# A transformer-like block on one core: the image is fetched behind the tokens, one root serves q and k, and gate products, turns and the last pair are placed anew

**Profile.** One profiled execution on the slowest core, in us unless ns is written; L12 is line 12 of the kernel. 1 busy time (PEld: TensorE's weight loads), 2 busy tenths in 40 slices (PEclk: granted clock), 3 DMA queues, 4 the chain that ended last, 5 costly groups with the idle time before them and its releaser, 6 DMA issues.

```text
span 147.1 us, 1897 instructions
## 1 busy us (share of the span) xinstructions
PE 133.6 (91%) x602; PEld 93.2 (63%) x605; DVE 114.8 (78%) x332; ACT 79.1 (54%) x116; POOL 30.0 (20%) x47
## 2 busy tenths in 40 slices
PE   6938899999989899998599999999999999999980
PEld 2313486446666376755346888787787878889950
DVE  3993950699998784999985945999998796978783
ACT  2111404495960613519816995766757767676630
POOL 8277320469920001008600000000000000000000
PEclk9996995999999999999959999999999999999997
DMA  4999500000000000000000999800110010001001
GB/s 140 260 230 216 104 0 0 4 0 0 0 0 0 2 7 0 0 0 0 0 0 10 286 247 253 217 4 0 52 50 4 0 42 8 0 0 47 3 4 50
DMA packets 4233, 8.24 MB, mean 56 GB/s; under 512 B 1950, under 2 KB 3310, under 8 KB 4128
## 3 DMA queue, kind: packets, MB, share of 16 engines
q1 hardware_dynamic: 3822, 7.68, 21.3%
q10 hardware_dynamic: 402, 0.45, 1.3%
HBM read 7.17 MB, written 0.96 MB: 55 GB/s over the span
## 4 chain that ended last, share of the span: by engine, by line
PE 63%; DVE 23%; DMA 6%; issue 3%; ACT 2%; ACTq 1%; DVEq 0%
PE psum L916 14%; PE psum L917 13%; PE psum L920 13%; PE psum L967 7%; DMA cst<-consts 6%; DVE qkc L672 4%; PE psum L1127 3%; PE psum L913 3%; PE psum L936 3%; DVE vc L684 2%; PE psum L929 2%; DVE stats L757 2%; DVE pooled L628 2%; DVE xnt L606 1%; PE psum L1063 1%
## 5 line engine op out<-in xcount | busy, mean ns | idle before, releaser
L855 DVE TENSOR_TENSOR h_lo<-hf,h_hi 128x960 fp32r<-128x960 f32 (+1 forms) x26 | 28.8, 1109 | 10.8 <-ACT hf L504 9.8
L503 ACT ACTIVATE h_hi<-psum 128x960 fp32r<-128x960 f32 (+1 forms) x26 | 24.3, 935 | 17.3 <-PE psum L920 17.3
L504 ACT ACTIVATE hf<-psum 128x960 f32<-128x960 f32 (+1 forms) x30 | 27.9, 931 | 1.6 <-PE psum L920 1.6
L916 PE MATMUL psum<-xn_hi,w_hi 97*128 97x480 f32 (+1 forms) x60 | 24.4, 407 | 0.1
L920 PE MATMUL psum<-xn_lo,w_hi 97*128 97x480 f32 (+1 forms) x60 | 22.4, 373 | 0.0
L917 PE MATMUL psum<-xn_hi,w_lo 97*128 97x480 f32 (+1 forms) x60 | 22.3, 372 | 0.0
L916 PE MATMUL psum<-h_hi,w_hi 128*96 128x480 f32 (+1 forms) x52 | 19.4, 373 | 0.6 <-DVE h_lo L855 0.6
L917 PE MATMUL psum<-h_hi,w_lo 128*96 128x480 f32 (+1 forms) x52 | 19.2, 369 | 0.0
L920 PE MATMUL psum<-h_lo,w_hi 128*96 128x480 f32 (+1 forms) x52 | 19.1, 368 | 0.0
L628 DVE TENSOR_REDUCE pooled<-psum 96x120 f32<-96x480 f32 (+1 forms) x15 | 9.2, 631 | 9.3 <-PE psum L967 9.3
L967 PE MATMUL psum<-xn,pars 97*96 97x480 f32 (+1 forms) x30 | 14.2, 620 | 0.6 <-ACT xn L399 0.6
(11 more groups left out here) (152 smaller groups left out, 190.4 us busy)
## 6 DMA issues: line engine op xcount, KB each, us to landing
gb<-gates SPq DMA_DIRECT2D x4, 720.0 KB, 8.4
xs<-x SPq DMA_DIRECT2D x1, 900.0 KB, 10.5
out<-xs SPq DMA_DIRECT2D x5, 180.0 KB, 2.0
xn<-gates SPq DMA_DIRECT2D x1, 720.0 KB, 15.0
w1s<-w SPq DMA_DIRECT2D x1, 576.0 KB
w2s<-w SPq DMA_DIRECT2D x1, 576.0 KB, 13.7
xte<-xt SPq DMA_DIRECT2D x2, 270.0 KB, 6.7
xte<-xt SPq DMA_DIRECT2D x2, 180.0 KB, 3.6
```

The lines of the kernel that those rows point to most:

```text
L503: act.activation(pair_of(h_hi, n), src, ACT.Gelu)
L504: act.activation(pair_of(hf, n), src, ACT.Gelu).then_inc(gelu_done, 1)
L855: dve.tensor_tensor(pair_of(h_lo, n), pair_of(hf, n), pair_of(h_hi, n).bitcast(F32), ALU.subtract).then_inc(h_split, 1)
L916: pe.matmul(o, w_h, m_h, start=start, stop=False)
```

**Timings so far.**

| | before |
|---|---|
| time, median of 2 runs | 150.78 us (149.31 to 152.25) |
| profiled execution: its own time, and its span | 148.84 us, 147.1 us |
| busy: PE / DVE / ACT / POOL | 133.6 / 114.8 / 79.1 / 30.0 us |
| chain that ended last: PE / DVE / DMA / issue | 63% / 23% / 6% / 3% |
| longest waits of PE: for `cst`, for `xn_lo`, for `idle_b` | 3.0 / 1.8 / 1.2 us |
| mean granted PE clock, 0-11.4 / 11.4-20 / 20-30 us | 1.00 / 0.80 / 0.83 |
| the same, 60-73 / 73-83 / 83-95 us | 1.00 / 0.83 / 1.00 |
| DVE busy, 60-73 / 73-83 / 83-95 / 95-110 / 110-135 us | 12.48 / 7.81 / 8.22 / 14.79 / 20.16 us |
| `gb` transfers: count, size, median from issue to landing | 4, 720 KB each, 8.4 us |

**Reference program.**

```python
def _L0_conv_ref(x, ...):               # x: layer norm over the channels
    qkv = einsum('bchw,oc->bohw', x, w_qkv) + b_qkv
    qkv = qkv.reshape(b, 3*c, 24, 2, 24, 2).max(axis=(3, 5))
    qkv = depthwise_conv_3x3(qkv, w_dw) + b_dw
    q, k, v = split(qkv, 3, axis=1)     # 8 heads of 12 channels x 576 pixels
    q = q / clip(norm(q, axis=-1), 1e-12)
    k = k / clip(norm(k, axis=-1), 1e-12)
    attn = einsum('bhcn,bhdn->bhcd', q, k) * temperature
    out = sum(topk_softmax(attn, kk) @ v * a for kk, a in ((6, a1), (8, a2), (9, a3), (9, a4)))
    out = repeat2x2(gelu(out))
    return einsum('bchw,oc->bohw', out, w_proj) + b_proj

def _L0_ffn_ref(x, ...):                # x: layer norm over the channels
    probs = softmax(x @ gate_w + gate_b)
    masked = probs * top2_mask(probs)
    masked = masked / (sum(masked) + 1e-9)
    h = gelu(einsum('bsd,edh->ebsh', x, w1) + b1)   # 4 experts, 96 -> 384
    y = einsum('ebsh,ehd->ebsd', h, w2) + b2
    return einsum('bse,ebsd->bsd', masked, y)

x = x + _L0_conv_ref(_ln_c(x))
x = x + _L0_ffn_ref(_ln_t(x))           # over tokens = pixels
```

**Modification.**

`x` is issued once the second piece of tokens is there. PE runs the first projections before the gate's weight products, which get a bank of their own. Of the gate's 20 products with x, 12 stay early, and the others come as 3, 2 and 3 at three places (they were 8 at one). Idle matmuls are fewer. K's late half is squared by ACT out of PSUM and evicted by DVE; the copy of Q's first turned half goes from DVE to ACT. One `rsqrt` covers q and k. In the second part, blocks 1 to 4 share their normalisation otherwise between engines, `turn2(1)`, `turn2(2)` come behind `second(2)` instead of `first(3)`, `turn2(3)` and `turn2(4)` at n = 9 and 11 instead of 4 and 6, the gates' turn at n = 7 instead of 5, and residual adds and `low2` with them. The last pair is done in two halves.

```diff
-QK_TURNS = {Q: (1, 2), K: (0, 5)}
-XG_FIRST = 12
+QK_TURNS = {Q: (1, 2), K: (0, 0)}
+XG_CUTS = (0, 12, 15, 17, NT)
-IDLE_START = 18
+IDLE_START = 16
 def owner2(k):
-    return (0, 1, 2, 0)[k % PH]
+    return ((0, 1, 2, 0) if k < 2 * PH else (1, 2, 1, 2) if k < 3 * PH else (0, 1, 2, 2))[k % PH]
...
                 sp.dma_start(xte[:, a * C:b * C], xt[:, a * C:b * C]).then_inc(xt_in[i], 16)
+            sp.wait_ge(xt_in[1], 16)
             sp.dma_start(xs[:, :], x).then_inc(x_in, 16)
...
             turn_copy(K, 0, 1)
-            k_evict(1)
             act.wait_ge(q_squared, 1)
-            k_square(1)
+            act.wait_ge(kconv_done, 2)
+            act.activation(half(sqj, 1), bank(5, cols=HP), ACT.Square, bias=conv_bias(K),
+                           accum_out=ssq[:, 2:3]).then_inc(k_squared, 1)
+            turn_copy(Q, 0, 2)
             turn_copy(Q, 1, 3)
             turn_copy(K, 1, 4)
             act.wait_ge(nmax_done, 1)
-            act.activation(ex[:, :], sc[:, :], ACT.Exp, scale=rn["r"][:, 0:1], bias=nbias[:, 0:1]).then_inc(exp_done, 1)
+            act.activation(ex[:, :], sc[:, :], ACT.Exp, bias=nmax[:, 0:1]).then_inc(exp_done, 1)
...
+            def last_gelus(n):
+                act.wait_ge(l2_done, 2 * (n - HB + 1))
+                for j in range(2):
+                    act.wait_ge(last_l1, j + 1)
+                    src = two_banks(n % 2 * 2, n // NPAIR)[:, j]
+                    act.activation(pair_of(h_hi, n)[:, j], src, ACT.Gelu)
+                    act.activation(pair_of(hf, n)[:, j], src, ACT.Gelu).then_inc(last_gelu, 1)
...
-            gelu(2)
+            gelu(3)
+            keep(0)
+            act.wait_ge(gs_done, 1)
+            act.activation(gth[:, :], gs[:, :], ACT.Tanh, scale=0.5).then_inc(tanh_done, 1)
+            gelu(4)
+            keep(1)
             take2(1)
             take2(2)
...
             gelu(7)
             keep(3)
-            for n in range(8, NB * NPAIR):
+            act.wait_ge(gate_turned, 1)
+            act.activation(gate_t[:, :], bank(7, NT * E, BPX), ACT.Copy).then_inc(gate_copied, 1)
+            gelu(8)
+            gelu(9)
+            take2(3)
+            gelu(10)
+            gelu(11)
+            take2(4)
+            for n in range(12, NB * NPAIR - 1):
                 gelu(n)
+            last_gelus(NB * NPAIR - 1)
...
-            dve.wait_ge(qkt_done, 2)
-            dve.tensor_copy(half(qkt, 0), bank(QK_TURNS[Q][0], cols=HP)).then_inc(qt_copied, 1)
             dve.wait_ge(k_squared, 2)
+            dve.tensor_scalar(half(qkc, 1, PIX), bank(5, cols=HP), pars[0:C, P_BDW + K:P_BDW + K + 1], None,
+                              ALU.add).then_inc(k_late, 1)
             need(mark(dve.tensor_tensor(ssq[:, 1:2], ssq[:, 1:2], ssq[:, 2:3], ALU.add)))
-            for _ in rsqrt(rn, slice(1, 2), C, ssq[:, 1:2], S_GUARD, ALU.max):
+            dve.wait_ge(q_squared, 1)
+            for _ in rsqrt(rn, slice(0, 2), C, ssq[:, 0:2], S_GUARD, ALU.max, rk_done):
                 pass
-            dve.tensor_copy(rkc[:, :], rn["r"][:, 1:2]).then_inc(rk_done, 1)
+            n = mark(dve.tensor_tensor(rqt[:, :], rn["r"][:, 0:1], pars[0:C, P_TEMP:P_TEMP + 1], ALU.mult))
...
-            low2(1)
-            low2(2)
             dve.wait_ge(tanh_done, 1)
...
+            split(4)
+            low2(1)
+            split(5)
+            low2(2)
-            split(4)
-            low2(3)
-            add_residual(0)
-            split(5)
-            for c in range(1, NB):
+            for c in range(2):
                 add_residual(c)
             for n in range(NPAIR, last + 1):
                 c, p = divmod(n, NPAIR)
-                split(n)
+                if n == last:
+                    last_splits(n)
+                else:
+                    split(n)
                 if n == 6:
+                    add_residual(2)
+                    add_residual(3)
+                if n == 7:
+                    add_residual(4)
+                if n == 9:
+                    low2(3)
+                if n == 11:
                     low2(4)
...
             idle(2, 0)
-            pe.wait_ge(cst_in, 16)
             pe.wait_ge(par_in, 32)
-            pe.matmul(bank(4, cols=E, at=NT * E), cst[0:C, K_CEN:K_CEN + C], pars[0:C, P_GATE:P_GATE + E], ...)
             for n in range(3):
                 project_qkv(n)
             turn(1)
-            pe.wait_ge(g1_copied, 1)
-            pe.matmul(bank(4, rows=C1, cols=E, at=NT * E), pars[0:C, P_PN:P_PN + C1], g1[:, :], ...)
+            pe.wait_ge(cst_in, 16)
+            pe.matmul(bank(4, cols=E, at=NT * E), cst[0:C, K_CEN:K_CEN + C], pars[0:C, P_GATE:P_GATE + E], ...)
             for n in range(3, 6):
                 project_qkv(n)
-            pe.wait_ge(g2_copied, 1)
+            pe.wait_ge(g1_copied, 1)
+            pe.matmul(bank(5, rows=C1, cols=E), pars[0:C, P_PN:P_PN + C1], g1[:, :], ...)
+            idle(2, 3)
             pe.wait_ge(x_in, 16)
-            x_scores(0, XG_FIRST)
-            pe.wait_ge(xn_ready, 2)
+            x_scores(0)
             idle(2, 3)
             turn(2)
-            idle(2, 5)
+            pe.wait_ge(g2_copied, 1)
             turn(3)
...
             ins.then_inc(score_done, 1)
-            v_convolve(0)
             pe.wait_ge(rk_done, 1)
             pe.matmul(bank(6, cols=C), ...).then_inc(spread_done, 1)
-            for t in range(1, 9):
+            for t in range(9):
                 v_convolve(t)
             pe.transpose(bank(3, cols=C, at=128), att_blk[:, :], ident[0:C, 0:C]).then_inc(att_turned, 1)
-            idle(2, 2)
+            x_scores(1)
             pe.matmul(bank(0, cols=HP), att_t[:, :], half(vc, 0), start=True, stop=True).then_inc(av_done, 1)
-            idle(2, 2)
+            x_scores(2)
             project(0).then_inc(x2p_done, 1)
-            x_scores(XG_FIRST, NT).then_inc(xg_done, 1)
             pe.wait_ge(v_tap, 8)
             pe.matmul(bank(1, cols=HP), att_t[:, :], half(vc, 1), start=True, stop=True).then_inc(av_done, 1)
-            idle(3, 2)
+            x_scores(3).then_inc(xg_done, 1)
+            idle(2, 2)
...
-            idle(5, 2)
+            idle(2, 2)
             turn2(0)
...
                 first(n)
-                if n == 3:
+                if n >= LAG:
+                    second(n - LAG)
+                if n == 4:
                     turn2(1)
                     turn2(2)
-                if n == 4:
-                    turn2(3)
-                if n == 5:
+                if n == 7:
                     pe.wait_ge(gate_done, 1)
                     pe.transpose(bank(7, NT * E, BPX), gate[:, :], ident[0:BPX, 0:BPX]).then_inc(gate_turned, 1)
-                if n == 6:
+                if n == 9:
+                    turn2(3)
+                if n == 11:
                     turn2(4)
-                if n >= LAG:
-                    second(n - LAG)
```

More of the change, by code:

```diff
@@ L71 @@
 S_GUARD = S_EPS2 + NT
-S_END = S_GUARD + 1
+S_END = S_GUARD + 2
 LN1_GROUPS = (0, PH, 2 * PH, NT)
@@ L165, in build @@
         vc = sb("vc", [C, PIX])
-        nbias = sb("nbias", [C, 1])
+        rqt = sb("rqt", [C, 1])
         warm = sb("warm", [C, 1])
@@ L170, in build @@
         rn = {n: sb("rn_" + n, [C, 2]) for n in ("v", "nv", "s", "t", "u", "y", "z", "w", "r")}
-        rkc = sb("rkc", [C, 1])
         aw = sb("aw", [C, NK])
@@ L220, in build @@
         vconv_done, v_half = sem("vconv_done"), sem("v_half")
-        kconv_done, k_ready, q_first, q_tap, v_first, v_tap = (
-            sem(n) for n in ("kconv_done", "k_ready", "q_first", "q_tap", "v_first", "v_tap"))
+        kconv_done, k_ready, k_late, q_first, q_tap, v_first, v_tap = (
+            sem(n) for n in ("kconv_done", "k_ready", "k_late", "q_first", "q_tap", "v_first", "v_tap"))
         aw_copied, aw_set = sem("aw_copied"), sem("aw_set")
@@ L225, in build @@
             sem(n) for n in ("q_squared", "k_squared", "rk_done", "spread_done"))
-        qkt_done, qkt_copied, qt_copied, score_done = (
-            sem(n) for n in ("qkt_done", "qkt_copied", "qt_copied", "score_done"))
+        qkt_done, qkt_copied, score_done = sem("qkt_done"), sem("qkt_copied"), sem("score_done")
         nmax_done, exp_done, att_ready, att_turned, att_copied = (
@@ L241, in build @@
         l1_done, gelu_done, h_split, l2_done = (sem(n) for n in ("l1_done", "gelu_done", "h_split", "l2_done"))
+        last_l1, last_gelu, last_split = sem("last_l1"), sem("last_gelu"), sem("last_split")
         y0_done, kept_gated, y_gated = sem("y0_done"), sem("kept_gated"), sem("y_gated")
@@ L407, in _ @@
             take(0)
-            act.wait_ge(g1_done, 1)
-            act.activation(g1[:, :], bank(4, cols=E, at=NT * E), ACT.Copy).then_inc(g1_copied, 1)
             act.wait_ge(ln1_rstd, 2)
@@ L412, in _ @@
             take(1)
+            act.wait_ge(g1_done, 1)
+            act.activation(g1[:, :], bank(4, cols=E, at=NT * E), ACT.Copy).then_inc(g1_copied, 1)
             act.wait_ge(g2_done, 1)
```

(95 more changed lines are left out.)

**Outcome.** Faster: a run takes 4.6% less time than it did.

| | before | after |
|---|---|---|
| time, median of all runs | 150.31 us (149.15 to 152.25, 10 runs) | 144.66 us (142.14 to 147.13, 11 runs) |
| ratio of the undisturbed runs | | 0.9535, 95% interval 0.949 to 0.958 |
| profiled execution: its own time, and its span | 148.84 us, 147.1 us | 145.58 us, 143.4 us |
| PE / DVE / ACT / POOL busy | 133.6 / 114.8 / 79.1 / 30.0 us | 130.5 / 113.1 / 79.6 / 31.1 us |
| longest waits of PE | 3.0 (`cst`), 1.8 (`xn_lo`), 1.2 (`idle_b`) us | 4.3 (`qkc`), 1.2 (`idle_b`), 1.0 (`qkc`, K's late half) us |

The kernel is faster: 0.9535 x 150.31 = 143.3 us. Some executions of a kernel run longer at a lower granted clock, the profiled one after among them; the ratio is taken from the others alone, and a second trace of nearly the same kernel, of 143.17 us, stands beside the profiled one where that matters.

What follows compares the result with a forecast made beforehand. The prediction took PE to bound most stretches, with short serial chains where PE waits. Its terms, 4.5 + 1.5 + 0.5 + 0.8 = 7.3 us, led from 150.78 to 143.5 us; it predicted 143.3 us, range 139.5 to 147.0.

Steps and rivals of the forecast that it cites:

- The main cause: Start: projecting first removes PE's `cst` wait of 2.97 us and the slow stretch behind it; 4.5 us.
- Attention: Attention: single root, gate products off the path between the two attention products, fewer idle matmuls; together 1.5 us.
- one root for q and k: Attention: exponential some 1.4 us forward, but nine V taps stand ahead of the turn, so only about 0.3 us shows.
- Moving the gate products and leaving out idle matmuls: Attention: eight gate products (1.76 us) leave the path, fewer idle matmuls; block 0's second turn comes 1.2 us earlier.
- Second part: Second part: 3.5 to 4 us gained at pair 7, most given back through the later gates; net 0.5 us.
- the turn's wait of 1.78 us: Second part: this wait goes, and with it the clock's fall to 0.83, worth 3.5 to 4 us at pair 7.
- Tail: Tail: the last pair in halves hides half of a split (0.96 us) and some of the gelus; 0.8 us.
- The strongest way to the other side: Late gates idle PE 5 us, clock drops, late image holds PE; near 151.5 us; slower by over 2%: 0.03.

**Why the prediction was right.**

The forecast was 143.3 us (139.5 to 147.0), 0.88 for faster by over 2%. The runs gave a ratio of 0.9535 (0.949 to 0.958), which is 143.3 us on 150.31, and a median of all runs of 144.66 us. The steps, one by one:

**The main cause: the projections no longer stand behind PE's wait for the constants `cst`. Right, in mechanism and size.** The forecast counted 4.5 us for PE's wait of 2.97 us and the slow clock behind it (0.80 in 11.4 to 20 us). The projections of block 0 began at 8.61 us instead of 11.65, which is 3.04 us, and took 2.63 us instead of 4.33, which is 1.70 us more, so that those of block 1 began 4.75 us sooner. None of the idle matmuls that were left out behind them plays a part in that. DVE's pool behind block 2 came 4.54 us sooner (26.35 to 21.81 us), and its chain of pools and taps moved as a whole, the lead being 4.54 us still at 39.80 us. With the new start alone in the old kernel the time was 145.4 us, 4.9 us under 150.31, out of 7.0 us in all (150.31 to 143.3). That is a difference of medians of a kernel that itself ran from 143.21 to 155.96 us beside it; what carries the argument is the two traces.

Fetching the image later was not needed: with the image issued at once the changed kernel took 143.62 us, and PE met `cst` at 11.48 us in both. But it may be a second way to the same gain, and was not tried by itself: with the image at once `cst` landed 9.1 and 7.3 us behind its issue in two traces, with the late image 5.9 to 6.5 us in four, at about the time when block 0 is ready.

**Attention: right in mechanism, a little small.** The forecast said that one root for q and k shows by 0.3 us only, since V's taps stand ahead on PE. The attention matrix was ready at 44.33 us and its turn waited for the taps until 44.82 us; the lead grew by 0.23 us (4.54 to 4.77). Moving the gate products and leaving out idle matmuls was put at 1.2 us and gave 1.6 us (4.77 to 6.39). Sum: 1.85 us against 1.5.

**Second part: gain and give-back were both foreseen and both sized low, and the net had the wrong sign.** The forecast had the turn's wait of 1.78 us and the slow clock after it vanish, 3.5 to 4 us by pair 7, and most of it given back, because the gates are copied two pairs later and DVE would wait about 3 us for them; a gain of 0.5 us was to be left. The wait and the slow stretch did vanish: the lead grew from 6.39 us at the low part of block 0 to 10.99 us at the split of pair 7, which is 4.6 us. Some 0.9 us of this is only put off: the turns of the last two blocks now come at pairs 9 and 11, where PE spent 0.33 and 0.55 us on them. Nor does the clock's share follow from the wait, as the forecast had it: with the new start alone PE waited the same 1.79 us and kept a granted clock of 1.00, where the kernel before fell to 0.66 (72 to 77 us). What decides it is open.

Then the gates came late. In the profiled execution DVE waited 5.46 us for them and PE 4.28 us behind it, PE then ran at a granted clock of 0.57 up to 94 us, and the lead fell from 10.87 us at the split of pair 9 to 4.76 us at the next. In a second trace, of the changed kernel with the image issued at once (span 141.0 us), the waits were 3.79 and 2.62 us. With the gates copied one pair sooner the kernel took 141.3 us, and with the spread gates read early from other data 139.15 us: the late gates cost about 4.1 us. From the low part of block 0 to the end the profiled execution lost 2.7 us of its lead (6.39 to 3.67), tail included, and the one with the span of 141.0 us only 0.3 us (6.1 us under 147.1). The give-back was mis-sized in two terms. The copy comes 7.8 us behind the split of pair 4, where it came 2.4 us behind it, so 5.5 us later and not some 4. And the forecast counted 8.4 us for the spread gates to land, where the first weighing could start only 10.5 to 12.2 us behind the copy, 1.8 us of which pass before the first of them is issued (75.25 to 77.07 us).

**Tail: a little large.** Halving the last pair was put at 0.8 us. From the split of the last pair but one to the last sum it took 5.22 us before and 4.69 us after: 0.5 us.

**The strongest way to the other side did not come, but half of it did.** It was PE idle for 5 us behind the late gates with a fallen clock, and the late image holding PE up. The first happened at 4.28 us and 0.57. The second did not: PE began the first gate products at 15.34 us without a wait for the image.

In short, for the execution with a span of 141.0 us: start 4.5, attention 1.85, second part -0.8 (the 0.3 us lost, less the tail's 0.5), tail 0.5, which is 6.1 us, against 4.5 + 1.5 + 0.5 + 0.8 = 7.3 us forecast from the higher median of 150.78. That sum gives 143.5 us, and the forecast says 143.3 without a word on the difference. That the measured 143.3 us is the same to the decimal is luck; that it fell well inside the range is due to the start, which was two thirds of the gain and sized right.

**What to carry to other kernels.**

Put first on an in-order engine the work whose inputs come first: one small product that waits for a late constant cost 3 us of idle time and 1.7 us of slow clock behind it, and no transfer had to move. When the producer of a long transfer is moved to a later place to close a hole, count the whole way to the first consumer, copy, write, read back: here 10 to 12 us, where DVE was ready for the first weighing 6.7 us behind the copy. Try such a move at each place separately; the gates one pair sooner were worth 2 us, and no wait for them at all 4 us. And read a small gain from traces where the kernel's own runs spread wider than the gain.

**What the runs showed of the hardware that was not expected.**

**The same PE program ran at full and at half clock in the same stretch.** From 47 to 59 us the changed kernel had a granted clock of 1.00. With only a later instruction moved, PE had 0.52 from 50 to 56 us while busy all 6.00 us, behind short products of four columns and a few idle matmuls, and the four projection matmuls took 2.13 us where they took 1.13 us. That is the 1.2 GHz level. The spans of the changed kernel go with the clock, if not strictly: 140.0 us at a mean clock of 0.984, 145.0 us at 0.953, but 141.3 us at 0.957. How much of the spread is the clock's and how much the landing of the gates (waits of 5.46 and 3.79 us in two traces) was not taken apart. "TensorE: Matmul & The Clock Gate" of the Trainium skill (What's actually happening) says that the number of matmuls at the low clock when a kernel starts varies from run to run. The traces show such a difference in the middle of a kernel.

**A small DVE instruction took over four times as long beside POOL.** In the kernel before, DVE's differences of the gates (`gdif`) ran beside POOL's subtractions for w2's low part; in the kernel after they ran beside POOL's normalisations, and POOL's subtractions fell on another DVE instruction (`gnum`). Timeline of before, then of after:

```profile
68.67 3.60 POOL L384 TENSOR_TENSOR w_lo<-w2s,w_hi 128x288 fp32r<-128x288 f32 x4
...
69.63 0.98 DVE L823 TENSOR_TENSOR gdif<-gs 120x320 f32<-120x320 f32 x1
...
73.29 0.19 DVE L835 TENSOR_SCALAR gnum<-gth 120x80 f32<-120x80 f32 x1
```

```profile
60.09 3.71 POOL L339 TENSOR_SCALAR xnt<-x2t,rs_r,rs_nmr 120x96 f32<-120x96 f32 x7 [8.83 <-DVE rs_nmr L612]
...
61.95 0.52 DVE L822 TENSOR_TENSOR gdif<-gs 120x320 f32<-120x320 f32 x1
...
63.77 2.35 POOL L384 TENSOR_TENSOR w_lo<-w2s,w_hi 128x288 fp32r<-128x288 f32 x3
63.77 0.85 DVE L832 TENSOR_SCALAR gnum<-gth 120x80 f32<-120x80 f32 x1
```

The differences took 0.98 and 0.52 us, and the instruction for `gnum` 0.19 us with POOL idle and 0.85 us beside its subtraction. "SBUF — State Buffer" of the Trainium skill (SBUF: two separate sides) says that GpSimd and DVE, when DVE's instruction has two inputs in SBUF or uses its two-port mode, share a pair of ports as a lock held for a whole instruction. The traces agree beside POOL's two-input subtraction. Beside its normalisation, which reads one tile, the differences were nearly twice as fast, which that sentence would not lead one to expect; no run shows them with POOL idle. Whether any of this moved the end was not tried.
